# Weight addresses of an expert tile: read from a table in SBUF, 16 registers a load, instead of being added up before each matmul

### What is the reference?

```python
x = x + tanh(g_xattn) * cross_attention(layernorm(x), ctx_768)
y = layernorm(x)
gate = softmax(y @ gate_w + gate_b)                 # 8 experts
values, which = top_k(gate, 2)
hidden = relu(y @ w1[e] + b1[e])                    # for each expert e: 256 -> 1024
expert = hidden @ w2[e] + b2[e]                     # 1024 -> 256
x = x + tanh(g_ffn) * sum over the 2 chosen experts of value * expert
```

### What was edited?

`part_at` holds the byte at which each of the four weight tensors begins (for `w1h` and `w1l` with 254 bytes added, as the instruction's address has it for an operand that is loaded as weights). GpSimd fills a table `adr` by four iotas in partition 0 of `VO`, a tensor of the attention that is free after its last use: for each of the 8 experts `NA` = 4·8 + 2·8 = 48 addresses, 32 for the matmuls of the hidden layer and 16 for those of the output. TensorE waits for them (`s_adr`) before the second stage. `base_tab` becomes `at_tab`, with the index of the expert's first entry in the table.

TensorE reads the index of a tile into a register (`load_at`) and then the 48 addresses into 48 registers, by three TENSOR_LOADs of 16 registers each (`load_adr`), each with an ISA instruction ahead that works out the place in the table. `part` takes the register as it is. The matmuls, their shapes and their order are unchanged.

```diff
+            pool.wait_ge(s_x1, B * T)
+            for k in range(2):
+                g.iota(adr[:, :, 0:4 * NH].rearrange("p e (c d k) -> p e c d k", d=ND, k=2)[:, :, :, :, k],
+                       [[2 * ND * H, E], [2 * P, NH], [2 * H, ND]], base=part_at[k],
+                       channel_multiplier=0).then_inc(s_adr, 1)
+                g.iota(adr[:, :, 4 * NH:NA].rearrange("p e (c k) -> p e c k", k=2)[:, :, :, k],
+                       [[2 * NH * D, E], [2 * D, NH]], base=part_at[2 + k],
+                       channel_multiplier=0).then_inc(s_adr, 1)
...
-            def load_base(s):
-                r = round_of(s)
-                pe.wait_ge(s_tab, 3 * (r + 1))
-                pe.reg_load(base_reg[s % 3], base_tab[0:1, s:s + 1])
-                base[s] = pe.snap(base_reg[s % 3], min_val=0, max_val=(E - 1) * 2 * ND * H, guaranteed_mod_val=0,
-                                  out_of_modulus=2 * ND * H)
-
-            def part(w_b, s, first, n):
-                return w_b[:, ds(base[s] + 2 * first, 2 * n)].bitcast(F16)
+            def load_at(s):
+                pe.wait_ge(s_tab, 3 * (round_of(s) + 1))
+                reg = pe.alloc_register(f"at{s}")
+                pe.reg_load(reg, at_tab[0:1, s:s + 1])
+                at_row[s] = pe.snap(reg, donate=True, min_val=0, max_val=(E - 1) * NA)
+
+            def load_adr(s, first):
+                regs = [pe.alloc_register(f"adr{s}_{first + n}") for n in range(2 * NH)]
+                pe.reg_load(regs, adr.rearrange("p e n -> p (e n)")[:, ds(at_row[s] + first, 2 * NH)])
+                for n, r in enumerate(regs):
+                    adr_of[s, first + n] = r
+
+            def part(k, s, n):
+                lo = part_at[k]
+                size = 2 * P if k < 2 else 2 * D
+                val = pe.snap(adr_of[s, n], donate=True, min_val=lo, max_val=lo + part_bytes - size,
+                              guaranteed_mod_val=lo % size, out_of_modulus=size)
+                return w_b[k][:, ds(val - lo, size)].bitcast(F16)
...
                     if s and c % (NH // 2) == 0:
                         pe.wait_ge(g_hb, 2 * s - 1 + 2 * c // NH)
+                    if c == NH // 2 and s >= 1:
+                        load_adr(s - 1, 4 * NH)
...
-                    if c == 2 and s + 2 < S:
-                        load_base(s + 2)
-                    wh, wl = (part(w, s, c * D, D) for w in (w2h_b, w2l_b))
+                    if s + 2 < S:
+                        if c == 1:
+                            load_at(s + 2)
+                        if c == 3:
+                            load_adr(s + 2, 0)
+                        if c == 5:
+                            load_adr(s + 2, 2 * NH)
+                    wh, wl = (part(2 + k, s, 4 * NH + 2 * c + k) for k in range(2))
```

More of the change, by code:

```diff
@@ L42, in gated_attention_and_routed_experts @@
     NHB = NH // 2
+    NA = 4 * NH + 2 * NH
+    W0 = 16512
+    part_bytes = 2 * E * ND * H
+    part_at = [W0 + k * part_bytes + (2 * (P - 1) if k < 2 else 0) for k in range(4)]
     assert ND == 2 and N == 4096 and LC <= P and NC <= 512 and S <= P and 2 * ND * H == N
@@ L89, in gated_attention_and_routed_experts @@
         row_tab = sb("row_tab", [1, S], I32)
-        base_tab = sb("base_tab", [1, S], I32)
+        at_tab = sb("at_tab", [1, S], I32)
         exp_tab = sb("exp_tab", [1, S], I32)
@@ L151, in gated_attention_and_routed_experts @@
         VO = sb("VO", [P, B * D])
+        adr = VO[0:1, 0:E * NA].bitcast(I32).rearrange("p (e n) -> p e n", e=E)
         xb = [sb(f"xb{i}", [P, T, D]) for i in range(1)]
@@ L241, in gated_attention_and_routed_experts @@
         s_posl = sem("s_posl")
+        s_adr = sem("s_adr")
         s_padc = sem("s_padc")
@@ L877, in tables @@
                 dve.wait_ge(s_rtab, 2 * r + 2)
-                v.tensor_scalar(base_tab[:, at], exp_tab[:, at], 2 * ND * H, None, ALU.mult).then_inc(s_tab, 2)
+                v.tensor_scalar(at_tab[:, at], exp_tab[:, at], NA, None, ALU.mult).then_inc(s_tab, 2)
             def pads():
@@ L1272, in _ @@
                 batch(b)
-            w1h_b, w1l_b, w2h_b, w2l_b = (w[:].bitcast(U8) for w in (w1h, w1l, w2h, w2l))
-            base_reg = [pe.alloc_register(f"base{i}") for i in range(3)]
-            base = {}
-            def load_base(s):
-                r = round_of(s)
-                pe.wait_ge(s_tab, 3 * (r + 1))
-                pe.reg_load(base_reg[s % 3], base_tab[0:1, s:s + 1])
-                base[s] = pe.snap(base_reg[s % 3], min_val=0, max_val=(E - 1) * 2 * ND * H, guaranteed_mod_val=0,
-                                  out_of_modulus=2 * ND * H)
-            def part(w_b, s, first, n):
-                return w_b[:, ds(base[s] + 2 * first, 2 * n)].bitcast(F16)
+            w_b = [w[:].bitcast(U8) for w in (w1h, w1l, w2h, w2l)]
+            at_row = {}
+            adr_of = {}
+            def load_at(s):
[14 more added lines that the diff above has]
+                return w_b[k][:, ds(val - lo, size)].bitcast(F16)
             def turn_rows(s):
@@ L1305, in hidden @@
                         pe.wait_ge(g_hb, 2 * s - 1 + 2 * c // NH)
+                    if c == NH // 2 and s >= 1:
+                        load_adr(s - 1, 4 * NH)
                     o = bank[c // 2][:, (c % 2) * 2 * P:(c % 2 + 1) * 2 * P]
                     for dc in range(ND):
-                        wh, wl = (part(w, s, dc * H + c * P, P) for w in (w1h_b, w1l_b))
+                        wh, wl = (part(k, s, (c * ND + dc) * 2 + k) for k in range(2))
                         xhl, xh = xt[:, 2 * dc * P:2 * (dc + 1) * P], xt[:, 2 * dc * P:(2 * dc + 1) * P]
@@ L1337, in _ @@
             pe.wait_ge(s_posl, 1)
-            load_base(0)
-            load_base(1)
+            pe.wait_ge(s_adr, 4)
+            load_at(0)
+            load_adr(0, 0)
+            load_adr(0, 2 * NH)
             turn_rows(0)
@@ L1342, in _ @@
             hidden(0)
+            load_at(1)
+            load_adr(1, 0)
+            load_adr(1, 2 * NH)
             for s in range(S):
@@ L1347, in _ @@
                     hidden(s + 1)
+                else:
+                    load_adr(s, 4 * NH)
                 output(s)
```

### What does the profiler show before the change?

How to read it: one execution, slowest core, us unless ns; L and a number is a source line. 1 busy time by engine, 2 the same in 40 slices (tenths; PEclk the granted TensorE clock), 3 DMA queues, 4 the chain that set the end, 5 groups by cost and what they waited for, 6 DMA issues and landing times.

```text
span 791.1 us, 19049 instructions
## 1 busy us (share of the span) xinstructions
PE 633.0 (80%) x4937; PEld 513.6 (65%) x4937; DVE 413.6 (52%) x1163; ACT 423.2 (54%) x1073; POOL 235.7 (30%) x269
## 2 busy tenths in 40 slices
PE   1967547617738454989999999999999999999992
PEld 1455445516527353678888788888888888888882
DVE  2044764783783683854455455555555545444451
ACT  0235245244252442556666666666666666666661
POOL 2000154134214402336664222222222222222221
PEclk9965555555555556989999999999999999999997
DMA  7300441243244203223322322222322222222211
GB/s 224 126 0 35 173 155 61 100 160 141 89 159 162 108 1 122 49 57 79 69 43 43 44 44 45 44 44 45 46 40 46 43 43 43 43 42 43 43 22 20
DMA packets 40205, 57.28 MB, mean 72 GB/s; under 512 B 6583, under 2 KB 34733, under 8 KB 38959
## 3 DMA queue, kind: packets, MB, share of 16 engines
q1 hardware_dynamic: 26047, 37.52, 15.2%
q0 software_dynamic: 14064, 18.55, 13.7%
HBM read 33.19 MB, written 24.49 MB: 73 GB/s over the span
## 4 chain that ended last, share of the span: by engine, by line
PE 55%; DVE 2%; issue 2%; DMA 1%; ACT 1%; DVEq 0%; POOL 0%; SPq 0%; ACTq 0%; POOLq 0%
PE hid L1315 10%; PE bank L1330 10%; PE hid L1311 8%; PE bank L1331 7%; PE bank L1332 7%; PE hid L1314 6%; PE hid L1312 4%; PE bank L1296 2%; DMA pool<-xs 0%; DMA out_dram<-pool,idx 0%; DVE pool L1062 0%; ACT pool L700 0%; DVE pool L1083 0%; DVE pool L1075 0%; POOL out_dram L564 0%
## 5 line engine op out<-in xcount | busy, mean ns | idle before, releaser
L564 POOL DMA_INDIRECT out_dram<-pool,idx x71 | 111.4, 1570 | 306.6 <-ACT pool L707 248.9
L1062 DVE TENSOR_TENSOR pool<-hid,pool 128x512 f32<-128x512 f32 x142 | 97.9, 691 | 159.7 <-ACT pool L691 153.4
L691 ACT ACTIVATE pool<-hid,b1s 128x128 f32<-128x128 f32 x568 | 165.1, 373 | 24.9 <-PE hid L1315 22.6
L1330 PE MATMUL bank<-w2h,pool 128*128 x568 | 155.2, 273 | 4.4 <-issue 2.3
L1311 PE MATMUL hid<-pool,w1h 128*128 128x256 f16 x568 | 156.1, 275 | 0.6 <-DVE pool L1062 0.6
L1315 PE MATMUL hid<-pool,w1h 128*128 128x256 f16 x568 | 155.7, 274 | 0.1
L1332 PE MATMUL bank<-w2h,pool 128*128 x568 | 154.6, 272 | 0.0
L1331 PE MATMUL bank<-w2l,pool 128*128 x568 | 154.6, 272 | 0.0
L1312 PE MATMUL hid<-pool,w1l 128*128 128x128 f16 x568 | 124.9, 220 | 0.0
L1314 PE MATMUL hid<-pool,w1l 128*128 128x128 f16 x568 | 124.8, 220 | 0.0
L700 ACT ACTIVATE pool<-pool 128x512 f16<-128x512 f32 x142 | 89.4, 630 | 22.9 <-DVE pool L1062 22.9
(11 more groups left out here) (212 smaller groups left out, 894.6 us busy)
## 6 DMA issues: line engine op xcount, KB each, us to landing
pool<-in_L_ffn_w_dram SPq DMA_DIRECT2D x16, 1024.0 KB, 7.3
pool<-xs SPq DMA_DIRECT2D x71, 132.5 KB
xb<-in_x_dram SPq DMA_DIRECT2D x4, 1024.0 KB, 9.6
out_dram<-xb SPq DMA_DIRECT2D x4, 1024.0 KB, 3.9
out_dram<-pool,idx POOLq DMA_INDIRECT x71
xs<-xext,dest POOLq DMA_INDIRECT x64
pool<-in_L_ffn_b_dram SPq DMA_DIRECT2D x1, 1024.0 KB, 5.0
w1h<-in_L_xattn_Wq_dram SPq DMA_DIRECT2D x1, 256.0 KB, 5.1
```

The lines of the kernel that those rows point to most:

```text
L564: g.indirect_dma_start(out=out_rows, out_offset=bass.IndirectOffsetOnAxis(ap=idx[s % U][:, 0:1], axis=0), in_=y2[s % 3], in_offset=None, c ...
L691: a.activation(hb[:, c * P:(c + 1) * P], bank[c // 2][:, (2 * (c % 2) + 1) * P:2 * (c % 2 + 1) * P], ACT.Identity, bias=b1s[:, ds(e * NH + ...
L1062: v.tensor_tensor(part, main, part, ALU.add).then_inc(g_hb, 1)
L1330: t.matmul(o, hh[s % 2][:, hs], wh, start=c == 0, stop=False)
```

### What were the times without the change?

| | |
|---|---|
| time, median of 3 runs | 792.27 us (792.18 to 792.4) |
| time of the profiled execution | 793.41 us |
| span of the profiled execution | 791.1 us |
| mean granted TensorE clock over the span | 0.82 |
| busy: TensorE, its weight loads | 633.0 us (80%), 513.6 us (65%) |
| busy: VectorE, ScalarE, GpSimd | 413.6 us (52%), 423.2 us (54%), 235.7 us (30%) |

### What did the forecast say?

TensorE's sequencer was taken as the bound, at 6.48 us a tile. With 5.60 us a tile, 66 tiles save 58 us, the start costs 1, so 792.27 becomes 735 us; range 725 to 870 us.

### Did it help?

The kernel now needs 4.8% less time.

The changed kernel takes 753.75 us (median of 4 runs, 753.01 to 755.48) against 792.22 us (792.05 to 792.4) of the kernel before: ratio 0.9517, 95% interval 0.9501 to 0.9534, that is 4.8% or 38.5 us faster. The forecast was 735 us. The measured time lies inside the range, and in the band of the rival "the loads are not covered" (748 to 775 us), not in that of the likeliest case (727 to 748 us). That it lies in the range says little for the sum behind the 735: the range (725 to 870) was drawn so wide to take in a part of the serial reads.

The account below looks back on a forecast made before the run.

Parts of the forecast that it names:

- the loads are not covered: Rival: TensorE's register loads show 0.1 to 0.15 us each, or take 1.3 to 1.5 us; 748 to 775 us, chance 0.18.
- the likeliest case: Loads covered, a tile of 5.5 to 5.75 us, the start free or 4 us: 727 to 748 us, chance 0.56.
- the serial reads: Rival at the 16-register loads: registers read one at a time, slower from 88 ns a register; chance 0.23, 0.07 below 870 us.
- What bounds the kernel before: Second stage: TensorE's sequencer delivers an address every 0.11 us and sets the 6.48 us tile; the array needs 5.51.
- the ledger: Sequencer's sum per tile: 47 ALU_OPs and one FUSED_REGOPS at 0.1125 us are 5.40 us, 1.08 for all else.
- T: Time of one 16-register load on TensorE's queue: 0.78 us, from 0.30 plus 15 further registers at 32 ns.
- The turning points: Sequencer's sum 1.62 + 3T stays under the array's 5.51 us up to T = 1.30, reaches 6.48 at 1.62.
- What covers the loads: In the output, three chunks issued in some 0.3 us give the array 0.98 us, covering a load of 0.78.
- the wait for `g_hb`: TensorE's wait ahead of the third load; VectorE ends that half only at 507.5, so the load might be uncovered.
- The next bound: With TensorE faster, ScalarE and VectorE's ring or the array holds a tile at 5.5 to 5.7 us; 5.60 taken.
- The ring: Chain of ScalarE and VectorE steps through a tile, from `y_scale` round to the next `y_scale`: 5.7 us.
- The start: Iotas covered by earlier work; three loads ahead of tile 0 and as many before tile 1: 1 us charged in all.

Follow-up runs that it names:

- experiment 8: Kernel before with four register additions a tile fewer (one part of w1l at a fixed address in odd hidden chunks): 756.59 us, ratio 0.9565.
- experiment 1: Changed kernel with its three 16-register loads spread apart, to hidden chunks 1 and 5 and output chunk 4: 730.37 us, ratio 0.9238.
- experiment 9: Changed kernel without GpSimd's indirect DMA scatter of the expert's result, a one-column copy in its place: 733.09 us, ratio 0.9270.
- experiment 2: TensorE reads no addresses: every tile uses expert 0's weights at fixed addresses, no register loaded or computed: 731.76 us, ratio 0.9262.

### Why was the prediction right or wrong, point by point?

- **What bounds the kernel before**: right. The sequencer of TensorE set the period (experiment 8); the ledger gave an addition 0.1125 us, it is worth 0.12.
- **T, the load of 16 registers**: the term was mis-sized, and this is the step that failed first. Forecast 0.78 us, measured 1.10, between the bounds of 0.30 and 4.27. The serial rival, with 88 ns or more a register, did not come: it is 53 ns from 1 to 16 registers and 64 ns from 8 to 16 (0.59, 1.106) and from 16 to 32 (2.13). The Trainium skill's 200 ns a register ("Runtime: NRT & Kernel Launch", "Instruction fetch mechanics"), stated for HBM, does not hold for a table in SBUF here.
- **The turning points**: right, and by them the mis-sized T is harmless for the sequencer's sum. 1.62 + 3 x 1.106 = 4.94 us is under the array's 5.51, and experiment 1 runs with the same three loads at 5.54.
- **What covers the loads**: this step failed, and there T was not harmless. The step took the loads one by one, a load of 0.78 us behind three chunks of output. The two loads of the output stand six matmuls apart, together they take 2.8 us, and the lead in front of them is about 16 matmuls. The hole is 0.41 us a tile: 66 x 0.41 = 27 us. What a load there gains or loses goes into the hole in full (experiment 9), so by an estimate from these numbers two loads of 0.78 us instead of 1.10 would have taken 0.64 us less and left no hole, even with the scatter. At T = 1.10 a pair of loads is too long for the lead. The rival had priced it (0.1 to 0.15 us a load or a T of 1.3 to 1.5, a tile of 5.8 to 6.2 us), but I gave it 0.18. Its reason was half right: the queue is shallower than assumed; the wait for `g_hb` cost nothing.
- **The hold-up by the scatter**: not foreseen. The spread of L1281 up to 507 ns was in the earlier trace rows, and I read it as a sign for the serial rival. It makes 0.22 us of the 0.41 (5.88 to 5.66 in experiment 9); the other 0.18 is the pair of loads.
- **The next bound**: right in kind, mis-sized. The ring was put at 5.7 us and a tile at 5.60; the ring takes 5.54 (experiment 2), the spread kernel, held by array and ring, runs at 5.54, and the array alone at 5.48.
- **The start**: 1 us was charged, and no such cost is seen. In the changed kernel's trace the first hidden layer starts at 306.3 us, in the one before at 308.1. The steady gain, 66 x 0.594 = 39.2 us, lies between the difference of the two traces (40.1) and that of the medians (38.5).

The sum with the measured terms, the array's 5.48 and the hole's 0.41: 792.2 - 66 x (6.48 - 5.89) = 753.3 us.

### What carries over to other kernels?

Where every operand of TensorE has an address that is computed on its queue, count the sequencer's instructions beside the array's time: each addition was worth 0.12 us, more than a matmul of 256 columns. Addresses read from a table in SBUF in blocks are cheaper, but a block is a stop of the sequencer: keep it shorter than what the queue holds (some 16 matmuls here) and give it as much array work before the next one. When the distances between starts show one hole a tile, always at the same matmul, move what stands before it: that was worth 23 us, more than half of what the change itself had gained.

### What did the runs show of the hardware that was not expected?

- A load of registers from SBUF on TensorE's queue: 0.30 to 0.31 us for 1, 0.59 for 8, 1.10 for 16, 2.13 for 32. From 8 on it is 0.08 us + 64 ns a register; a single one costs more than that line gives.
- TensorE's sequencer got 15 to 16 matmuls ahead of the array where nothing held it up, and never more than 17.
- A register load of TensorE during which the packets of an indirect DMA of GpSimd begin takes some 0.3 us longer (1.10 to 1.39, with up to 1.46 in the changed kernel; without the DMA at most 1.12). One that starts over 0.2 us behind the first packet takes at most 0.04 us longer, though the packets still move.
